# A decoder block on one core: query and key parts go to the stacked operands directly, in 96 transfers of 32 KB

**Profile.** The page is one execution under the profiler, slowest core; times in us unless marked ns, Lnnn a source line. Parts: engine busy times, 40 slices in busy tenths (PEclk is TensorE's granted clock), DMA queues, the critical chain, the costliest instruction groups (busy, mean ns, idle before and its releaser), DMA issues. The chain is left out here.

```text
span 2226.1 us, 34663 instructions
## 1 busy us (share of the span) xinstructions
PE 1930.7 (87%) x12351; PEld 1129.6 (51%) x12351; DVE 1131.5 (51%) x2376; ACT 778.3 (35%) x1210; POOL 396.1 (18%) x404
## 2 busy tenths in 40 slices
PE   3579888989898989898989899988999957999995
PEld 2246335633563356345634563455356334867864
DVE  6624864485459545854585468446743631201111
ACT  0033453345334524352345234514442712032130
POOL 1003201310140024002400240033004010302303
PEclk8579998999999999999999899999999967999998
DMA  6503400340052016001600160015000003433314
GB/s 235 52 2 78 40 2 30 79 40 2 30 94 24 1 38 101 10 2 62 86 1 11 52 86 2 10 51 76 2 11 8 1 13 111 111 99 66 89 48 104
DMA packets 97317, 109.09 MB, mean 49 GB/s; under 512 B 9089, under 2 KB 91874, under 8 KB 97033
## 3 DMA queue, kind: packets, MB, share of 16 engines
q1 hardware_dynamic: 83136, 84.97, 19.0%
q0 software_dynamic: 9984, 12.77, 3.2%
q10 hardware_dynamic: 4048, 9.29, 1.2%
HBM read 70.85 MB, written 42.53 MB: 51 GB/s over the span
## 5 line engine op out<-in xcount | busy, mean ns | idle before, releaser
L602 ACT ACTIVATE pr_x<-psum,key_bias,k_inv 128x512 f32<-128x512 f32 x416 | 300.3, 774 | 343.7 <-PE psum L845 332.4
L1110 DVE TENSOR_TENSOR xn_x<-xn_x,pr_x 128x1024 f32<-128x1024 f32 x240 | 292.6, 1219 | 60.3 <-ACT pr_x L602 58.8
L845 PE MATMUL psum<-qT,xk 64*64 64x512 f32 x2176 | 301.2, 624 | 3.5 <-DVE sumT_x L1115 1.6
L857 PE MATMUL psum<-pr_x,xv 64*64 64x512 f32 x2176 | 285.8, 595 | 0.0
L992 DVE TENSOR_REDUCE nmax<-psum 128x1 f32<-128x512 f32 (+3 forms) x512 | 220.4, 484 | 65.3 <-PE psum L718 59.8
L586 ACT ACTIVATE pr_s<-psum 128x512 f32<-128x512 f32 x320 | 170.7, 608 | 183.0 <-PE psum L727 181.3
L715 PE MATMUL psum<-k_stack,q_stack 96*128 96x512 bf16 (+3 forms) x512 | 135.5, 325 | 39.0 <-DVE nmax L992 21.9
L1312 PE MATMUL psum<-xeT,w 128*128 128x384 f32 x512 | 167.4, 490 | 0.0
L478 POOL TENSOR_TENSOR inv_r<-var_r,minus_half 128x4 f32<-128x4 f32 x8 | 8.1, 1007 | 895.1 <-DVE var_r L968 895.1
L1324 PE MATMUL psum<-w,hT 128*128 128x256 f32 x768 | 166.4, 379 | 0.0
L857 PEld LDWEIGHTS psum<-pr_x,xv 64*64 64x64 f32 x2176 | 84.1, 135 | 148.1 <-issue 146.6
(11 more groups left out here) (219 smaller groups left out, 2733.2 us busy)
## 6 DMA issues: line engine op xcount, KB each, us to landing
w<-in_L_ffn_w SPq DMA_DIRECT2D x16, 1024.0 KB, 9.6
parts<-pr_s SPq DMA_DIRECT2D x48, 256.0 KB, 2.1
q_stack<-parts SPq DMA_DIRECT2D x48, 256.0 KB, 8.9
k_stack<-parts SPq DMA_DIRECT2D x48, 256.0 KB, 19.3
cb<-in_ctx SPq DMA_DIRECT2D x8, 1152.0 KB
xe<-expert_in SPq DMA_DIRECT2D x8, 792.0 KB, 6.3
expert_in<-xn_x ACTq DMA_DIRECT2D x12, 512.0 KB, 8.3
xs<-in_x SPq DMA_DIRECT2D x8, 512.0 KB, 3.6
```

Source lines behind the costliest of these rows:

```text
L602: nc.scalar.activation(pr_x[:, (2 * i + hh) % NPX, :], SX(k - 2 + hh), ACT.Exp, bias=bias, scale=k_inv[:, j * XH + h:j * XH + h + 1]).then ...
L845: mm(dst[to:to + XD, :], xk[lo:lo + XD, hp, j * P + to:j * P + to + XD], qT[lo:lo + XD, hp, :], start=True, stop=True, tile_position=(lo, to),
L857: mm(SUMS[rt][to:to + XD, :], xv[lo:lo + XD, j, 2 * hp + hh, :], pr_x[lo:lo + XD, (2 * i + hh) % NPX, :], start=j == 0, stop=j == KT - 1, ...
L1110: V.tensor_tensor(added, both_heads(i - 1) if j == 1 else added, both_heads(i), ALU.add).then_inc(tiles_added.sem, 1)
```

**Timings so far.**

| | before |
|---|---|
| median of 3 runs | 2216.24 us (2216.22 to 2223.89) |
| the profiled execution | 2227.82 us, span 2226.1 us |
| PE busy | 1930.7 us (87%) |
| DVE busy | 1131.5 us (51%) |
| ACT busy | 778.3 us (35%) |
| parts<-pr_s, SyncE's queue | 48 transfers of 256.0 KB, 2.1 us to landing |
| q_stack<-parts | 48 transfers of 256.0 KB, 8.9 us |
| k_stack<-parts | 48 transfers of 256.0 KB, 19.3 us |

**Computes.**

```python
def _L0_attn_ref(x, Wq, bq, Wk, bk, Wv, bv, Wm, bm):
    ...
    H = 16
    HS = D // H
    SCALE = HS ** 0.5
    ...
    q = heads(Wq, bq)
    k = heads(Wk, bk)
    v = heads(Wv, bv)
    scores = jnp.einsum('bhqd,bhkd->bhqk', q, k) / SCALE
    ...
    probs = jax.nn.softmax(scores, axis=-1)
    attn = jnp.einsum('bhqk,bhkd->bhqd', probs, v)
...
x = x + _L0_attn_ref(_layernorm(x, axis=-1), ...)
x = x + _L0_xattn_ref(ctx_768, _layernorm(x, axis=-1), mask_BxS2_bk0, ...)
x = x + _L0_ffn_ref(_layernorm(x, axis=-1), ...)
```

**Change tried.** Each part goes straight from its tile to the stacks, with no stay in device memory. For each band that uses a part, eight transfers are issued; each takes the 16 partitions of one head of either chunk and both chunks, so two rows of 1 KB from each partition, 32 KB, and puts them on the band's 16 partitions at heads h and h + 8. With six bands for the query and six for the key these are 96 transfers. Each waits only for its own part. TensorE waits for all 96.

```diff
+PAIRS = H // C
...
-            "parts": dram("parts", (2, 3, D, S), BF16),
...
-        stored = C_("parts_stored", 6 * 16)
-        stacked = C_("parts_stacked", 2 * NPART * 16)
+        stacked = C_("parts_stacked", 2 * NPART * PAIRS * 16)
...
                                     sp.wait_ge(rested.sem, rested.of(sec.s, 2 + qk_ + 1))
-                                sp.dma_start(scratch["parts"][qk_, j, :, :].rearrange("(c p) s -> p c s", p=P),
-                                             part[qk_][:, j, :, :]).then_inc(stored.sem, 16)
-                        sp.wait_ge(stored.sem, stored.of(sec.s, 6 * 16))
-                        for qk_, order in enumerate((Q_PARTS, K_PARTS)):
-                            for j, p in enumerate(order):
-                                sp.dma_start(stack[qk_][j * HS:(j + 1) * HS, :, :],
-                                             scratch["parts"][qk_, p, :, :].rearrange("(h d) s -> d h s", d=HS)
-                                             ).then_inc(stacked.sem, 16)
+                                for at_, p in enumerate((Q_PARTS, K_PARTS)[qk_]):
+                                    for h in range(PAIRS if p == j else 0):
+                                        sp.dma_start(stack[qk_][at_ * HS:(at_ + 1) * HS, h:H:PAIRS, :],
+                                                     part[qk_][h * HS:(h + 1) * HS, j, :, :]).then_inc(stacked.sem, 16)
...
-                            pe.wait_ge(stacked.sem, stacked.of(sec.s, 2 * NPART * 16))
+                            pe.wait_ge(stacked.sem, stacked.of(sec.s, 2 * NPART * PAIRS * 16))
```

**Outcome.** New time over old: 1.0696, so slower.

| | before | after |
|---|---|---|
| median | 2220.06 us (4 runs) | 2377.14 us (4 runs, 2369.96 to 2377.4) |
| ratio | 1 | 1.0696 (95% interval 1.066 to 1.0733) |
| span of the profiled execution | 2226.1 us | 2375.6 us |
| PE busy | 1930.7 us | 1961.7 us |

The change makes the kernel 7% slower; the spans differ by 149.5 us. They answer to the earlier trace rows.

The account below looks back on a forecast made before the run. SyncE's 96 issues were taken to bound the stacks: 35 us plus 2 us to land, so first-section scores start near 81 us instead of 83 and steady sections are unchanged. 2216.2 - 2 = 2214 us, range 2205 to 2265.

Parts of the forecast that it names:

- Where the change acts: Opening of each section: only the first waits for the stacks, 12.42 us at most to regain; steady sections allow 49.5 us.
- the transfers' own time: Filling the stacks in each section: 3 MB at 114 GB/s, the rate with every DMA engine busy, need 27 us.
- the price of an issue: SyncE's queue in each section: 96 issues at 0.36 us each, 35 us, from a span of 0.24 to 0.45 us.
- The way to the slower side: At 0.6 us an issue, scores start 20 us later first, 10 us in seven steady sections: about 2306 us; slower, chance 0.33.

**Why the prediction was wrong.**

The main cause of the 7%: one queue issues the 96 transfers one after the other at 0.65 us each in the mean (0.63 us for most), 62.7 us a section, where before there were 6 stores and 12 loads of 256 KB, and the 12 loads took 9.7 us to issue. The first section's scores started at 107.46 us instead of 83.15, and each of the seven loop turns, which need the stacks 49.5 us after the first issue (53.1 us in the first turn), waited 11.7 to 14.8 us. TensorE's waits for the stacks rose from 12.4 to 135.5 us, 123 of the 149.5 us lost. With the same bytes on the same path in 48 transfers of 64 KB (a form that measures the cost and doesn't put the rows where the heads need them), an issue still took 0.634 us, no turn waited, and the kernel took 0.9975 of the time before (0.9956 to 0.9993). So the direct path as such is not the cause. The number of issues alone is enough: with the stay in device memory kept and only its 12 loads cut into 96 of 32 KB, the kernel took 2375.5 us in one run, as long as with the change.

Where the change acts was predicted rightly: the first section waits for the stacks and can give back at most 12.4 us; the turns have 49.5 us before they pay. The run with 48 transfers agrees with both: 5.2 us gained in the first section and nothing lost in the turns.

The prediction set the transfers' own time, 27 us at 114 GB/s, beside the issues. It was no part of the answer. After the change the DMA engines were busy for 0.26 of the time at 53 GB/s. They would have kept pace with twice the rate: with 64 KB an issue it was 101 GB/s.

The step that failed is the price of an issue. It was taken as 0.36 us, between 0.24 us for a single small row and 0.45 us, the median of loads of 256 KB out of memory. It measured 0.593 us in the median, and from one issue to the next 0.63 us for most and 0.65 us in the mean. Three things were wrong in it:

- It was put below the median of the loads, towards the price of the small row, and no row showed that a smaller load is cheaper. Out of memory an issue cost 0.475 us for 32 KB, and 0.465 us for the first six loads of 256 KB; from tile to tile it was 0.63 us for 32 KB and for 64 KB. A smaller transfer was not cheaper to issue. A larger one was dearer only where transfers had piled up: the next six loads of 256 KB took 1.15 us each.
- No row had both sides in a tile. The same 96 pieces took 45.6 us to issue out of memory and 62.7 us from tile to tile, 17 us more. At the price out of memory the direct list and the 1.5 us behind it would have taken some 47 us and fitted into the 49.5 (an estimate from these two runs).
- The duration in the row was used as the distance between two issues. Another 0.04 us lies between the two.

At the predicted 0.36 us the list takes 35 us and fits into 49.5; it took 62.7 us and didn't. The cost has a knee there, so that a term wrong by a factor of 1.8 turned no difference into 7%. The way to the slower side had been named with 0.6 us an issue and 2306 us; that case was right in kind, but the range ended at 2265 us, below it. It was also too low: it had 90 us of waits where 123 came, because the list took 62.7 us and more where it had 58 us, in eight sections; and it left out what TensorE loses besides the waits.

That last part is 26 us: 13.5 us in the seven stretches from the first product for the maxima to the store of the maxima, most of which took about 57.6 us where they took about 55.8 before (granted clock 0.93 for 0.97), and 11.4 us in the six stretches from the store of the residual to the first issue of the next turn (in one of them 0.54 and 0.78 for 0.66 and 1.00). TensorE was busy 31 us longer with the same 12,351 instructions. In the last 6 us of a wait the granted clock was 0.50, which is the level of 1.2 GHz; over the first 5 us of the maxima behind it 0.57, and over the rest of them 0.97. The page "TensorE: Matmul & The Clock Gate" of the Trainium skill, Part 1, says that the clock is set by how busy TensorE has been of late; this trace agrees in so far as the first product after a wait of 14.66 us took 0.60 us and after no wait 0.39 us.

That the idle wait slows the maxima is shown: with products that nobody reads put in each wait until no idle time was left, the stretch took 54.27 us at a granted clock of 1.00 in six of seven turns, 21.2 us less in all than with the change. The added products outlasted the waits, so that kernel took 2414.1 us. With 12 us of products, which left 1.2 to 3.6 us of each wait idle, the maxima gained 5.1 us and the kernel next to nothing (2375.6 us against 2377.1 us). Why the stretch up to the next turn's first issue is slower stays open: with the waits filled it regained 4.5 of its 11.4 us.

Two queues show that the limit is each issuing engine's own: with the key's 48 issues on SyncE and the query's on ScalarE, in one run, they took 0.67 and 0.68 us each at the same time, and the first section's stacks were ready at 82.58 us. Whether the engine or its queue sets the price isn't shown, as each list had both to itself. The page "DMA: Bandwidth & Descriptors" of the Trainium skill, section "Issuing engines are not separate DMA queues", says that issuing from several engines saves only the time to initiate a transfer, "usually small relative to the DMA itself". The first half agrees: both lists were issued in 34.1 us instead of 62.7. The second doesn't hold here: an issue takes 0.63 us, a transfer lands in 2.0 us while several are under way, and the issues were the whole bound. On ScalarE the issues had a price of their own: 30 us in each turn in which it did not evacuate, and 2411.7 us for the kernel.

**What to carry to other kernels.**

Count issues before bytes: here a list of small transfers on one queue took its number times 0.47 us out of memory and 0.65 us from tile to tile, and no less for fewer bytes. Add the time until the last one lands, here 1.5 us, and compare the sum with the time from the first issue to the first use, read from the trace. Below it the list is free; above it every microsecond is paid in every turn. Saving a stay in memory is worth it only if it doesn't multiply the issues: with half as many, in the form that only measures the cost, it was a gain of 0.25%, with all 96 a loss of 7%.

**What was not expected of the hardware.**

- An issue with both sides in SBUF held SyncE's queue for 585 ns at least and 593 ns in the median, at 32 KB, and 597 ns at 64 KB; one out of memory 423 ns in the median at 32 KB.
- Two queues issued such transfers beside each other with little loss: 0.67 and 0.68 us an issue, against 0.65 us in the mean on one.
- A 128x512 f32 product took 0.86 us of TensorE at a granted clock of 1.00 (28 of them lengthened a turn's stretch by 24.1 us); the trace records each as two instructions of 0.43 us.
